# Stacked score operands: a DRAM scratch replaced by SBUF-to-SBUF copies per slot

**Profile.** How to read it: one execution, slowest core, us unless ns; L and a number is a source line. 1 busy time by engine, 2 the same in 40 slices (tenths; PEclk the granted TensorE clock), 3 DMA queues, 4 the chain that set the end, 5 groups by cost and what they waited for, 6 DMA issues and landing times.

```text
span 476.8 us, 10536 instructions
## 1 busy us (share of the span) xinstructions
PE 418.1 (88%) x3684; PEld 357.5 (75%) x3684; DVE 374.2 (78%) x793; ACT 240.0 (50%) x474; POOL 181.1 (38%) x193
## 2 busy tenths in 40 slices
PE   3738997999889997999799997999799997989995
PEld 3626696868877787869787787779786887669884
DVE  5738765888968887888978888889888886977564
ACT  2406635375635556375626655565536562565323
POOL 8401214233640545244531446054523353044514
PEclk9959997999989998999989999999989998999998
DMA  7891335012710435012801344032700271020000
GB/s 262 308 238 41 128 75 93 2 47 83 159 32 4 127 80 109 1 45 82 187 1 30 96 109 79 1 109 67 138 1 23 82 148 42 15 60 1 24 1 22
DMA packets 27769, 37.55 MB, mean 79 GB/s; under 512 B 2640, under 2 KB 24672, under 8 KB 25952
## 3 DMA queue, kind: packets, MB, share of 16 engines
q1 hardware_dynamic: 27744, 37.22, 30.8%
HBM read 28.68 MB, written 8.40 MB: 78 GB/s over the span
## 4 chain that ended last, share of the span: by engine, by line
PE 42%; issue 17%; DMA 13%; DVE 11%; POOL 9%; SPq 5%; ACT 2%; POOLq 1%; DVEq 0%
PE bk L1142 10%; DMA KS<-k_scratch 10%; PE bk L1027 7%; PE bk L1077 6%; PE bk L1018 4%; POOL s L483 3%; SPq L348 3%; PE bk L1104 3%; PE bk L1036 3%; PE bk L1176 3%; DVE qp L772 2%; PE bk L1052 2%; POOL x L476 2%; POOL acc L472 1%; POOL kp L497 1%
## 5 line engine op out<-in xcount | busy, mean ns | idle before, releaser
L752 DVE TENSOR_REDUCE mx<-bk 128x2 f32<-128x512 f32 x128 | 84.0, 684 | 34.8 <-PE bk L1077 34.5
L621 ACT ACTIVATE PT<-bk 128x512 f32<-128x512 f32 x128 | 71.8, 595 | 29.3 <-PE bk L1104 29.0
L1077 PE MATMUL bk<-KS,QS 97*128 97x256 bf16 x256 | 53.0, 298 | 19.0 <-DMA KS<-k_scratch 12.0
L458 POOL TENSOR_TENSOR adj_i<-adj_i,edge 128x880 f32<-128x880 f32 x8 | 15.4, 1919 | 101.4 <-DVE cnt L789 101.4
L1104 PE MATMUL bk<-QS,KS 99*128 99x256 bf16 x256 | 47.2, 276 | 1.0 <-DMA QS<-mxp 0.6
L483 POOL TENSOR_TENSOR s<-s,mx 128x320 f32<-128x320 f32 x32 | 23.3, 728 | 48.1 <-DVE mx L914 48.1
L1077 PEld LDWEIGHTS bk<-KS,QS 97*128 97x128 bf16 x256 | 18.4, 104 | 28.2 <-issue 18.3
L438 POOL TENSOR_TENSOR hT_lo_part<-hT_lo_part_f,cw 128x512 fp32r<-128x512 f32 x24 | 31.9, 1328 | 17.4 <-DVE cw L814 17.2
L530 ACT ACTIVATE hT_lo_part_f<-bk,col 128x256 f32<-128x256 f32 x64 | 26.8, 472 | 17.9 <-PE bk L1027 17.3
L1176 PE MATMUL bk<-PT,VS 128*32 128x256 f32 x512 | 32.6, 384 | 0.2 <-ACT PT L621 0.2
L1052 PE MATMUL bk<-qkvw_hi 128*128 128x256 f32 x136 | 24.8, 319 | 8.9 <-DMA QS<-q_scratch 8.9
(11 more groups left out here) (157 smaller groups left out, 1143.1 us busy)
## 6 DMA issues: line engine op xcount, KB each, us to landing
adj_i<-in_adj SPq DMA_DIRECT2D x8, 440.0 KB, 3.4
q_scratch<-qp SPq DMA_DIRECT2D x8, 384.0 KB, 3.9
k_scratch<-kp SPq DMA_DIRECT2D x8, 384.0 KB, 2.5
QS<-q_scratch SPq DMA_DIRECT2D x8, 384.0 KB, 4.8
KS<-k_scratch SPq DMA_DIRECT2D x24, 128.0 KB, 6.9
KS<-k_scratch SPq DMA_DIRECT2D x8, 384.0 KB, 7.9
xt<-in_x SPq DMA_DIRECT2D x8, 256.0 KB, 3.1
QS<-q_scratch SPq DMA_DIRECT2D x8, 256.0 KB, 5.9
```

Source lines behind the costliest of these rows:

```text
L621: nc.scalar.activation(PT[:, n % PT_HEADS].rearrange("p t q -> p (t q)"), ST_BK[n % 2][:], ACT.Exp, scale=SCALE).then_inc(exp_done, 1)
L752: nc.vector.tensor_reduce(mx[:, t, n:n + 2], S_BK[j % 2][:].rearrange("p (h q) -> p h q", h=2), AX_X, ALU.max).then_inc(max_done, 1)
L1077: last = mm(S_BK[j % 2][:, i * L:(i + 1) * L], QS[0:SCORE_K, n + i, t * P:(t + 1) * P], KS[0:SCORE_K, n + i, :], start=True, stop=True)
```

**Timings so far.**

- median of 3 runs: 470.95 us (470.38 to 474.27)
- profiled execution, span: 476.8 us
- TensorE matmul busy: 418.1 us (88%)
- VectorE busy: 374.2 us (78%)
- ScalarE / GpSimd busy: 240.0 us (50%) / 181.1 us (38%)
- DMA: 37.55 MB, 79 GB/s on average
- KS<-k_scratch, 128 KB each, issue to landing: 6.9 us (median)
- chain that ended last: PE 42%, issue 17%, DMA 13%, DVE 11%, POOL 9%
- of it, DMA KS<-k_scratch: 10%

**Reference program.**

```python
normed = _adaln(x, cond, w_adaln1, b_adaln1)
q = (normed @ wq.T + bq).reshape(B, L, NH, HD)
k = (normed @ wk.T + bk).reshape(B, L, NH, HD)
v = (normed @ wv.T + bv).reshape(B, L, NH, HD)
scores = jnp.einsum('blhd,bmhd->bhlm', q, k) / math.sqrt(HD)
scores = jnp.where(key_padding_mask[:, None, None, :], -jnp.inf, scores)
attn = jax.nn.softmax(scores, axis=-1)
attn_out = jnp.einsum('bhlm,bmhd->blhd', attn, v).reshape(B, L, D)
x = x + attn_out @ wo.T + bo
h = jax.nn.gelu(_adaln(x, cond, w_adaln2, b_adaln2) @ w1.T + b1, approximate=False)
x = x + h @ w2.T + b2
```

**Modification.** The two DRAM scratches, their writes and their semaphores go. Each slot of QS and KS is now filled by one copy from the tile of its part, qp or kp, in SBUF. The copies of a part wait only for that part. There are twelve of them per batch, 128 KB each, from 128 partitions onto 16, where there were two writes and seven reads. The order of the slots of KS changes only in form. The columns of the weights are permuted in another way, so that a part's tile unrolls into heads and features in the order of a slot. Engines that overwrite qp and kp now wait for the copies of the batch before instead of for the scratch writes. TensorE's wait for the remainders moves ahead of that for QS.

```diff
-Q_RUNS = ((0, 1, 2), (0,), (0, 1))
-K_RUNS = ((0,), (0,), (0, 1, 2), (1,))
-NSLOT = sum(len(run) for run in Q_RUNS)
+Q_SLOTS = (0, 1, 2, 0, 0, 1)
+K_SLOTS = (0, 0, 0, 1, 2, 1)
+NSLOT = len(Q_SLOTS)
...
-                def parts_out(low, parts, scr, sent):
-                    sp.wait_ge(low, a + 1)
-                    sp.dma_start(scr.rearrange("r (k p) q -> p r k q", p=P), parts[:]).then_inc(sent, 16)
-
-                def stack(dst, runs, scr, sem_):
-                    at = 0
-                    for run in runs:
-                        n = len(run)
-                        sp.dma_start(dst[at * HD:(at + n) * HD].rearrange("p h q -> p (h q)"),
-                                     scr[run[0]:run[0] + n].rearrange("r (d h) q -> (r d) (h q)", h=NH)).then_inc(sem_, 16)
-                        at += n
+                def stack(dst, slots, parts, r, ready, sent):
+                    sp.wait_ge(*ready)
+                    for at, part in enumerate(slots):
+                        if part == r:
+                            sp.dma_start(dst[at * HD:(at + 1) * HD],
+                                         parts[:, r]).then_inc(sent, 16)
...
-                    parts_out(low_q, qp, q_scr, q_out)
-                    parts_out(low_k, kp, k_scr, k_out)
...
-                    sp.wait_ge(q_out, 16 * (a + 1))
-                    stack(QS, Q_RUNS, q_scr, q_stack)
-                    sp.wait_ge(k_out, 16 * (a + 1))
-                    stack(KS, K_RUNS, k_scr, k_stack)
+                    stack(QS, Q_SLOTS, qp, 0, (hi_done, 2 * ND * a + ND), q_stack)
+                    stack(QS, Q_SLOTS, qp, 1, (mid_done, 2 * a + 1), q_stack)
+                    stack(QS, Q_SLOTS, qp, 2, (low_q, a + 1), q_stack)
+                    stack(KS, K_SLOTS, kp, 0, (hi_done, 2 * ND * (a + 1)), k_stack)
+                    stack(KS, K_SLOTS, kp, 1, (mid_done, 2 * (a + 1)), k_stack)
+                    stack(KS, K_SLOTS, kp, 2, (low_k, a + 1), k_stack)
...
-                            pe.wait_ge(q_stack, 16 * len(Q_RUNS) * (a + 1))
+                            pe.wait_ge(rest_done, 2 * ND * (a + 1))
+                            pe.wait_ge(q_stack, 16 * NSLOT * (a + 1))
...
-                            pe.wait_ge(k_stack, 16 * (len(K_RUNS) + 1) * (a + 1))
-                            pe.wait_ge(rest_done, 2 * ND * (a + 1))
+                            pe.wait_ge(k_stack, 16 * (NSLOT + 1) * (a + 1))
...
-    by_feature = np.arange(D).reshape(NH, HD).T.reshape(D)
+    by_feature = np.arange(D).reshape(HPT, ND, HD).transpose(1, 2, 0).reshape(D)
```

More of the change, by code:

```diff
@@ L196, in build @@
         quest_scr = nc.dram_tensor("quest_scratch", [B, D], F32, kind="Internal").ap()
-        q_scr = nc.dram_tensor("q_scratch", [3, D, L], BF16, kind="Internal").ap()
-        k_scr = nc.dram_tensor("k_scratch", [3, D, L], BF16, kind="Internal").ap()
         bk = [ctx.enter_context(nc.psum_tensor(f"bk{i}", [P, 512], F32)) for i in range(8)]
@@ L231, in build @@
         ones_done = sem("ones_done")
-        q_out, k_out = sem("q_out"), sem("k_out")
         q_stack, k_stack = sem("q_stack"), sem("k_stack")
@@ L465, in step @@
                     pool.wait_ge(mid_done, 2 * h + 1)
-                    pool.wait_ge(q_out, 16 * h)
+                    pool.wait_ge(q_stack, 16 * NSLOT * h)
                     nc.gpsimd.tensor_tensor(qp[:, 2], qrest[:], qp[:, 1], ALU.subtract).then_inc(low_q, 1)
@@ L495, in step @@
                     pool.wait_ge(mid_done, 2 * h + 2)
-                    pool.wait_ge(k_out, 16 * h)
+                    pool.wait_ge(k_stack, 16 * (NSLOT + 1) * h)
                     nc.gpsimd.tensor_tensor(kp[:, 2], krest[:], kp[:, 1], ALU.subtract).then_inc(low_k, 1)
@@ L551, in weight_parts, with high_parts @@
                     nc.scalar.activation(w, f32, ACT.Copy).then_inc(w_hi, 1)
-                def high_parts(n, parts, sent, c):
+                def high_parts(n, parts, sent, each, c):
                     act.wait_ge(qk_psum, 2 * h + n + 1)
-                    act.wait_ge(sent, 16 * h)
+                    act.wait_ge(sent, 16 * each * h)
                     for k in range(ND):
@@ L635, in step @@
                     if h is not None and n == 7:
-                        high_parts(0, qp, q_out, C_BQ)
+                        high_parts(0, qp, q_stack, NSLOT, C_BQ)
                     if a is not None and b is None and n == 7:
@@ L652, in step @@
                 if h is not None:
-                    high_parts(1, kp, k_out, C_BK)
+                    high_parts(1, kp, k_stack, NSLOT + 1, C_BK)
                 if h is not None and a is None:
```

**Forecast.** TensorE, busy 88% of the span, was taken as the bound, with 26.9 us of score waits. Regaining 13 to 14 of 18.0 us plus 7.5 of 8.9 gives about 21; 471 less 21 is 450 us, range 443 to 458.

**Effect.** Run time went down by 3.2%.

The changed kernel takes 458.85 us (median of 4 runs, 456.29 to 460.58), beside 472.61 us for the kernel before (median of 4, 470.38 to 478.5). The ratio is 0.968, with a 95% interval of 0.961 to 0.976. The change makes the kernel faster by 3 to 4%. Of the seven runs of the kernel before in the second comparison, two (481.12 and 481.14 us) are over 1.5% above its fastest and are left out of the ratios; the other five have a median of 476.23 us.

A forecast was written before the change was run, and what follows sets the result against it.

The forecast's parts named there:

- the write that leaves the chain: Between low part of k and first score matmul: the change takes the DRAM scratch write off this chain.
- the copies that start early: Stack filling: copies of high and middle parts go before the low part exists; one copy stays behind low k.
- The steady waits should go entirely: TensorE per batch: last copy lands about 3 us after low k, some 7 us before TensorE asks, so waits vanish.
- 1.7 us of 2.3 per batch: Third score unit, needing VectorE's first maximum: runs near 292.1 instead of 293.77 us, regaining about three quarters of the wait.
- 18.0 us of waits: TensorE at the scores: 12.0 us waiting for KS plus 6.0 us put down to issue; 13 to 14 regained.
- 7.5 of 8.9 us: First batch, TensorE's wait for QS: 7.5 us of 8.9 regained, VectorE being free for maxima only from 27.45 us.
- the copies still take some microseconds: First batch: time the copies still need, a reason for counting only 7.5 of the 8.9 us QS wait.
- the strongest way to the other side: SBUF copies far below DRAM load rate: KS 2 us later per batch gives 485 us; slower by over 1%: 0.03.

The follow-up runs named there:

- the second comparison: Changed kernel against the kernel before, measured again on the chip of the experiments: 457.0 against 477.24 us, ratio 0.961 (0.954 to 0.968).

**Why the prediction was right in direction and cause, and where its sum was off.**

The forecast was 450 us, 21 us less than before, in a range of 443 to 458. Measured were 13.8 us less by the medians of the first comparison (472.61 to 458.85) and 20.2 us in the second (477.24 to 457.0; 19.2 us from the 476.23 us of the five shorter runs). The 458.85 us lie just above the range and the 457.0 us just within it. The direction was right, and so was the cause in the loop. That the sum came near is in part luck: a gain of 7.5 us that did not come and one of about the same size that had been left out nearly cancel.

**Main cause.** The gain comes from what is no longer queued behind the low part of k. In the kernel before, k's write and all seven stack reads, three of them q's, came behind it, and KS was there only 12.7 us later; TensorE asked for it about 10.4 us after the low part and stood still for the last 2.29 us. With the DRAM scratch kept and only q's three reads sent before the wait for the low part of k, the kernel took 458.03 us, against 457.0 us for the change and 477.24 us before. With the direct copies kept but all held back until the low part of k was there, it took 495.23 us. So the order, not the copy within SBUF, makes the gain. The forecast had named both, the write that leaves the chain and the copies that start early; of the two only the early start was needed.

**"The steady waits should go entirely": right.** After the change TensorE finds KS ready in every batch but the first. In the batch whose scores start at 275.3 us the last copy has landed at 269.1 us, 4 us after the low part of k and 6 us before the request, where 3 and 7 had been estimated.

**"1.7 us of 2.3 per batch", because VectorE's casts hold the first maximum back: right.** The third score unit is now the one that waits, 0.58 us for VectorE. From batch to batch the loop takes 49.8 us, where the batch of the kernel before that kept its full clock took 51.5 us (291.80 to 343.33). With the clock loss removed from the kernel before, by dummy matmuls in the wait, it took 469.74 us; the 12.7 us from there to 457.0 us are what the waits themselves were worth (13.5 us from the first batch's scores to the last's, by the traces), against 13 to 14 forecast. The 18.0 us of waits of which the forecast took three quarters hold 1.0 us of the first batch's wait for KS, a small slip.

**"7.5 of 8.9 us" of the first batch's wait for QS: wrong.** The first score starts at 34.5 us, 0.5 us later than before. In all traces it starts at 34.4 to 34.9 us with the direct copies sent early, at 34.0 and 32.8 us with the old transfers in their old order, and at 35.9 us with only q's reads moved, so nothing of the 7.5 us came. The step that failed was "the copies still take some microseconds": they were given no price. There is nothing to hide them behind in the first batch: TensorE idled 7.6 us there for QS and 3.7 us more for KS. Twelve copies of 128 KB are 1.57 MB, and at the 118 to 131 GB/s measured they take 12 to 13 us from the first one at 20.1 us, an estimate; the first score started 14.4 us after it. The two weight loads sent behind them are not to blame: held back until KS had landed, they left the start at 34.4 us. What had been named as the strongest way to the other side, copies within SBUF that run far below the rate of the loads from DRAM, was thus real, and it only stayed harmless in the loop because 6 us of slack lie behind them there. Held back until the low part of k, they brought KS 1.7 us later than before and took 495.23 us, 18 us more than before, where the forecast had priced a delay of 2 us at 14.

**The clock: left out.** In the kernel before, TensorE's granted clock fell to 0.50 (1.2 GHz) for 3.4 to 6.8 us at or behind six of the seven waits for KS that follow the first batch's, and the matmuls behind ran at half speed: 25 in 5 us instead of 46. Keeping TensorE busy in the wait took the time from 477.24 to 469.74 us, 7.5 us that the forecast had put at nothing (3 to 9 us by the interval of the ratio). It stands in place of the 7.5 us of the first batch. It also fits the scatter: one of the seven waits, of 2.29 us, was not followed by a fall, and the kernel before varied from 470.4 to 481.1 us, the changed one from 456.3 to 460.6 us. In the seven runs of the kernel before in the second comparison the two shortest (473.22 and 475.31 us) have the highest mean granted clocks, 0.968 and 0.969, and the other five, 476.23 to 481.14 us, 0.951 to 0.962. That the scatter comes from the number of falls is still argued, not shown: only one execution of the kernel before has a trace.

**What to carry to other kernels.**

When an engine waits for a group of transfers, look first at what stands in the queue behind the last operand to be made. Send everything that is ready ahead of that wait; here the move of three reads gave, within the noise, all that a new data path gave (458.03 against 457.0 us), though with under 2 us of slack in the loop instead of 6. Before a way through DRAM is replaced by copies inside SBUF, price the copies by their rate, and look for a stage with no slack, such as the first batch. A wait of TensorE can cost more than its length, as here, where the clock fell at six of seven; dummy matmuls in the wait tell the two costs apart cheaply.

**What the runs showed of the hardware that was not expected.**

Copies from 128 partitions to 16 within SBUF ran at 113 to 131 GB/s while the DMA engines were busy without a gap. The reads from DRAM onto 16, 32 or 48 partitions, with the output store among them, ran at 160 to 201 GB/s in the kernel before, and the weight loads of its start, onto 128 partitions, at 345 to 411 GB/s. The Trainium skill, page "SBUF — State Buffer", section "Door 1: The DMA port swizzle", says that the rate of a transfer depends on how many of 16 ports its partitions reach; by its table an aligned block of 16 partitions reaches four, which gives an estimate of 109 GB/s from the page's 435 GB/s. The measured 113 to 131 GB/s are 4 to 20% above that estimate, and the measurement decides. No run here changed the number of partitions alone, so the ports as the cause are not shown.

A copy also holds SyncE's queue longer, 0.60 us per issue (median) against 0.42 us for a stack read from DRAM. That cost nothing in the loop, where TensorE no longer waits for KS.

In the kernel before, the granted clock fell to half at or behind waits of TensorE of 1.87, 2.08, 2.37, 2.38, 2.56 and 3.41 us, and behind one of 2.29 us it did not. With dummy matmuls in front, the 0.65 to 2.11 us of wait that were left in the later batches were never followed by a fall.
